# Orthonormal columns built on a second engine beside the Householder steps, and the side work of the rotation spread over other steps

## The diff under test

1. The entries' chunks go over 12 steps instead of 8: of three steps, each gets two of the six matmuls of two chunks. They begin at step 9 instead of 16.
2. The choice of the scaling, 18 VectorE instructions between two reflections, is cut in six pieces that stand beside six reflections, in straight code.
3. GpSimd works out U itself, one column per reflection: from the reflection's coefficients it keeps zu = P times the reflections so far, and writes column j of U by seven instructions, of which two are over 96x192 elements. ScalarE's copy of the next dots now also waits until GpSimd has taken row j (`row_taken`).
4. The inverse of the triangular factor, and the product with P^T, are gone. TensorE waits for GpSimd's last column, turns U in three transposes, and goes on as before. The products for M use four PSUM banks in turn instead of two.

```diff
-                INV = 6
+                spare = [bank(f"spare{k}", ctx) for k in range(2)]
                 KROWS = (P, P, R)
                 tri = sb("tri", [RK, 2, RK], ctx=ctx)
-                pT = sb("pT", [RK, C], ctx=ctx)
                 uT = sb("uT", [RK, C], ctx=ctx)
-                power = sb("power", [RK, 2, RK], ctx=ctx)
-                prod = sb("prod", [RK, RK], ctx=ctx)
-                tmp = sb("tmp", [RK, RK], ctx=ctx)
-                s1 = sb("s1", [RK, 8], ctx=ctx)
+                zu = sb("zu", [QR_P, QR_T, RK], ctx=ctx)
+                u = sb("u", [QR_P, QR_T, RK], ctx=ctx)
+                ucol = sb("ucol", [QR_P, QR_T, RK], ctx=ctx)
+                nvq = sb("nvq", [QR_P, 2], ctx=ctx)
+                nrow = sb("nrow", [QR_P, RK], ctx=ctx)
...
-                AT_ENTRIES, AT_NORM, AT_TERMS, AT_SQUARES = 16, 28, 28, 40
+                NL = 2 + 3 + B
+                AT_ENTRIES, AT_NORM, AT_TERMS, AT_SQUARES = 9, 23, 30, 42
+                CHUNKS = 8
...
+                        sp.dma_start(zu[:, :, :], w["rot_P"].rearrange("(t p) d -> p t d", p=QR_P)).then_inc(loaded.sem, 16)
...
-                        repeat(dve, 0, AT_ENTRIES + 1, lambda j, n, u: reflect(j))
+                        repeat(dve, 0, AT_ENTRIES + 2, lambda j, n, u: reflect(j))
                         dve.wait_ge(w2_loaded.sem, w2_loaded.at(16 * NL))
-                        repeat(dve, AT_ENTRIES + 1, 8, lambda j, n, u: reflect(j, lambda: entries(n, u)))
+                        with dve.Fori(0, CHUNKS // 2) as i:
+                            reflect(3 * i + (AT_ENTRIES + 2), lambda: entries(2 * i, 0))
+                            reflect(3 * i + (AT_ENTRIES + 3), lambda: entries(2 * i + 1, 1))
+                            reflect(3 * i + (AT_ENTRIES + 4))
                         step.n = products = 8
-                        repeat(dve, AT_ENTRIES + 9, AT_NORM - AT_ENTRIES - 9, lambda j, n, u: reflect(j))
-                        dve.wait_ge(grid_in.sem, grid_in.at(16 * B))
...
-                        mark["first"] = step(dve.tensor_tensor(tm4, sq4, eye4, ALU.add))
-                        repeat(dve, AT_NORM, AT_TERMS + 1 - AT_NORM, lambda j, n, u: reflect(j))
+                        AFTER = AT_ENTRIES + 2 + 3 * (CHUNKS // 2)
+                        for j in range(AFTER, AT_NORM + 1):
+                            reflect(j)
+                        def skewed():
+                            dve.wait_ge(grid_in.sem, grid_in.at(16 * B))
+                            product()
+                            tr = two[0:RK, 0:B * RK].rearrange("p (b c) -> p b c", b=B)
+                            step(dve.tensor_tensor(skew[:, :, 0, :], up[:, :, :], tr, ALU.subtract))
+                            step(dve.tensor_scalar(skew[:, :, 1, :], skew[:, :, 0, :], -1.0, None, ALU.mult))
+                            step(dve.tensor_tensor(absA[:, :, :], skew[:, :, 0, :], skew[:, :, 1, :], ALU.max))
+                        def row_sums():
+                            mark["ones"] = step(dve.memset(onesr[:, :], 1.0))
+                            mark["sums"] = step(dve.tensor_reduce(rs[:, :], absA[:, :, :], AX_X, ALU.add))
...
+                        def first_term():
+                            for b in range(B):
+                                step(dve.tensor_scalar(skew[:, b, :, :], skew[:, b, :, :], sc[:, b:b + 1], None, ALU.mult))
+                            step(dve.tensor_scalar(sq4, sk4, 1.0 / TAYLOR, None, ALU.mult))
+                            mark["first"] = step(dve.tensor_tensor(tm4, sq4, eye4, ALU.add))
+                        for n, beside in enumerate((skewed, row_sums, largest, compared, chosen, first_term)):
+                            reflect(AT_NORM + 1 + n, beside)
+                        for j in range(AT_NORM + 7, AT_TERMS + 1):
+                            reflect(j)
                         repeat(dve, AT_TERMS + 1, HORNER, lambda j, n, u: reflect(j, lambda: horner(n)))
...
-                        step(dve.tensor_tensor(tmp[:, :], z[0:RK, 0, :], tri[:, 1, :], ALU.mult))
...
-                        mark["uT"] = step(dve.tensor_scalar(uT[:, :], wide2[0:RK, 0:C], s1[:, 1:2], None, ALU.mult))
+                        mark["uT"] = step(dve.tensor_copy(uT[:, :], wide[0:RK, 0:C]))
                         product()
                         for b in range(B):
-                            mark["g", b] = step(dve.tensor_copy(g_u[:, b, :], (wide if b == 0 else wide2)[0:RK, 0:C]))
+                            mark["g", b] = step(dve.tensor_copy(g_u[:, b, :], spare[b][0:RK, 0:C]))
                         for i in range(3 * B):
                             K = KROWS[i % 3]
                             product()
                             mark["m", i] = step(dve.tensor_copy(m_rot[0:K, i // 3, i % 3, :],
-                                                                (wide if i % 2 == 0 else wide2)[0:K, 0:C]))
+                                                                (wide, wide2, dots, two)[i % 4][0:K, 0:C]))
...
                             act.wait_ge(qr_dots.sem, qr_dots.at(j + 1))
+                            act.wait_ge(row_taken.sem, row_taken.at(j))
...
-                        def entries(c, u):
-                            pe.wait_ge(dve_done.sem, dve_done.at(c - 1))
-                            for t in range(QR_T):
-                                mm = pe.matmul((wide if u % 2 == 0 else wide2)[0:B, :], s_thirds[:, t, :],
-                                               wv[:, t, bass.ds(c, 1), :].rearrange("p o c -> p (o c)"),
-                                               start=t == 0, stop=t == QR_T - 1)
-                            done(mm)
+                        def entry(c, t, into):
+                            if t == 0:
+                                pe.wait_ge(dve_done.sem, dve_done.at(c - 1))
+                            mm = pe.matmul(into[0:B, :], s_thirds[:, t, :],
+                                           wv[:, t, bass.ds(c, 1), :].rearrange("p o c -> p (o c)"),
+                                           start=t == 0, stop=t == QR_T - 1)
+                            if t == QR_T - 1:
+                                done(mm)
...
-                        def with_entries(j, c, u):
-                            products(j)
-                            entries(c, u)
                         repeat(pe, 0, AT_ENTRIES, lambda j, n, u: products(j))
                         pe.wait_ge(w2_loaded.sem, w2_loaded.at(16 * NL))
-                        repeat(pe, AT_ENTRIES, 8, with_entries)
-                        repeat(pe, AT_ENTRIES + 8, AT_NORM - AT_ENTRIES - 8, lambda j, n, u: products(j))
+                        with pe.Fori(0, CHUNKS // 2) as i:
+                            products(3 * i + AT_ENTRIES)
+                            entry(2 * i, 0, wide)
+                            entry(2 * i, 1, wide)
+                            products(3 * i + (AT_ENTRIES + 1))
+                            entry(2 * i, 2, wide)
+                            entry(2 * i + 1, 0, wide2)
+                            products(3 * i + (AT_ENTRIES + 2))
+                            entry(2 * i + 1, 1, wide2)
+                            entry(2 * i + 1, 2, wide2)
+                        for j in range(AT_ENTRIES + 3 * (CHUNKS // 2), AT_NORM + 1):
+                            products(j)
                         pe.wait_ge(grid_in.sem, grid_in.at(16 * B))
                         for b in range(B):
                             mm = pe.transpose(two[0:RK, b * RK:(b + 1) * RK], up[:, b, :], ident[0:RK, 0:RK])
                         done(mm)
+                        products(AT_NORM + 1)
+                        products(AT_NORM + 2)
                         after("sums")
                         done(pe.transpose(wide[0:B, 0:RK], rs[:, :], ident[0:RK, 0:RK]))
+                        products(AT_NORM + 3)
                         after("norm")
                         done(pe.matmul(wide2[0:RK, 0:B], onesr[:, :], bigd[:, :], start=True, stop=True))
-                        after("first")
-                        repeat(pe, AT_NORM, AT_TERMS - AT_NORM, lambda j, n, u: products(j))
+                        for j in range(AT_NORM + 4, AT_TERMS):
+                            products(j)
                         repeat(pe, AT_TERMS, HORNER, lambda j, n, u: with_term(j, n))
                         repeat(pe, AT_TERMS + HORNER, AT_SQUARES - AT_TERMS - HORNER, lambda j, n, u: products(j))
                         pe.wait_ge(g_split.sem, g_split.at(HORNER))
                         repeat(pe, AT_SQUARES, SQUARINGS, lambda j, n, u: with_square(j, n))
                         repeat(pe, AT_SQUARES + SQUARINGS, RK - AT_SQUARES - SQUARINGS, lambda j, n, u: products(j))
-                        after(("power", 0))
-                        done(pe.transpose(wide[0:RK, 0:RK], power[:, 0, :], ident[0:RK, 0:RK]))
-                        after("turned")
-                        for k in range(1, INV):
```

(108 more changed lines are left out.)

## The computation

```python
v = silu(cond) @ W.T + b                 # 2016 entries for each of 2 batch rows
A = zeros(B, 64, 64); A[iu, ju] = v; A[ju, iu] = -v
R = expm(A)                              # per batch row
U, _ = qr(P)                             # P is 288 x 64
z = x @ U
x = x + (z @ R - z) @ U.T                # = x + x @ (U (R - I) U.T)
```

## Where the time went without the edit

| what | us |
|---|---|
| median of 3 runs | 2997.3 (2995.75 to 3005.31) |
| profiled execution, its own time | 3024.96 |
| its span | 3023.2 |
| rotation stage in the timeline, first DMA issue to last eviction | 67.31 to 393.09 |
| one plain reflection inside a hardware loop (start to start of ScalarE's copy, 133.31 to 137.57) | 4.26 |
| one plain reflection in straight code (start to start of v, 200.57 to 204.43) | 3.86 |
| its wait of VectorE between v and the copied dots | 1.62 |

### One profiled run, no edit

How to read it: one execution, slowest core, us unless ns; L and a number is a source line. 1 busy time by engine, 2 the same in 40 slices (tenths; PEclk the granted TensorE clock), 3 DMA queues, 4 the chain that set the end, 5 groups by cost and what they waited for, 6 DMA issues and landing times. The chain is left out here.

```text
span 3023.2 us, 49108 instructions
## 1 busy us (share of the span) xinstructions
PE 2552.2 (84%) x18402; PEld 1683.6 (56%) x18402; DVE 1999.1 (66%) x3862; ACT 1300.8 (43%) x2646; POOL 144.1 (5%) x292
## 2 busy tenths in 40 slices
PE   6477678988995997998899588989895898799788
PEld 3336453345333985335533388989895334533378
DVE  1457658947976645994696665454657895799564
ACT  1000035854883114585488321111114586478521
POOL 0000010000000001001001000000001000100000
PEclk9975577998997998799799799999998799889889
DMA  4200000000001000000000110110000000000100
GB/s 146 49 1 0 0 10 2 17 13 1 9 17 43 1 17 10 5 14 12 1 13 18 40 40 8 32 40 0 1 0 26 1 17 13 1 6 17 48 1 32
DMA packets 46218, 54.32 MB, mean 18 GB/s; under 512 B 21769, under 2 KB 36315, under 8 KB 45744
## 3 DMA queue, kind: packets, MB, share of 16 engines
q1 hardware_dynamic: 46034, 51.83, 6.0%
HBM read 47.93 MB, written 2.70 MB: 17 GB/s over the span
## 5 line engine op out<-in xcount | busy, mean ns | idle before, releaser
L1301 DVE TENSOR_REDUCE mx<-row_ps 128x2 f32<-128x1024 f32 x768 | 918.6, 1220 | 84.6 <-PE row_ps L1204 80.2
L1282 ACT ACTIVATE pr<-cps 128x512 f32<-128x512 f32 x1536 | 825.2, 600 | 167.3 <-PE cps L1223 145.2
L1204 PE MATMUL row_ps<-ks,qs 54*128 54x512 f32 x1536 | 473.4, 499 | 50.9 <-DVE mx L1301 45.3
L1223 PE MATMUL cps<-qs,ks 56*128 56x512 f32 x1536 | 507.9, 491 | 6.5 <-ACT pr L1282 2.9
L1237 PE MATMUL o_ps<-pr,val 128*32 128x256 f32 (+1 forms) x5760 | 485.0, 412 | 0.0
L1223 PEld LDWEIGHTS cps<-qs,ks 56*128 56x128 f32 x1536 | 212.2, 191 | 340.4 <-ACT pr L1282 273.0
L1508 ACT ACTIVATE oT<-up 128x512 f32<-128x512 f32 (+1 forms) x240 | 133.3, 555 | 555.8 <-PE up L799 543.3
L797 PE MATMUL up<-hh,w1h 128*128 (+1 forms) x864 | 249.9, 289 | 66.4 <-DVE w L723 66.4
L1204 PEld LDWEIGHTS row_ps<-ks,qs 54*128 54x128 f32 x1536 | 194.2, 208 | 126.7 <-DVE mx L1301 118.3
L1531 PE MATMUL dn<-w2h,gh 128*128 128x288 f32 x864 | 255.4, 296 | 0.0
L1532 PE MATMUL dn<-w2l,gh 128*128 128x288 f32 x864 | 255.0, 295 | 0.0
(11 more groups left out here) (265 smaller groups left out, 3314.1 us busy)
## 6 DMA issues: line engine op xcount, KB each, us to landing
inv_b<-inv_d SPq DMA_DIRECT2D x168, 64.0 KB, 2.0
w2r<-in_fc_w SPq DMA_DIRECT2D x6, 1296.0 KB
w1r<-in_fc_w SPq DMA_DIRECT2D x12, 576.0 KB
wa<-in_ada_w SPq DMA_DIRECT2D x6, 864.0 KB
wv<-in_rot_W SPq DMA_DIRECT2D x3, 1536.0 KB
sums<-o_sb SPq DMA_DIRECT2D x168, 2.0 KB, 1.8
wqr<-in_qkv_w SPq DMA_DIRECT2D x6, 432.0 KB
w1r<-in_fc_w SPq DMA_DIRECT2D x18, 144.0 KB
```

What stands on the lines that cost most here:

```text
L1204: mm = pe.matmul(row_ps[half][:, h, :], qs[r:r + KD, p, t * P:t * P + P], ks[r:r + KD, p, half * 512:half * 512 + 512], start=True, stop=True)
L1223: pe.matmul(col_ps[n % 3][:, :], ks[r:r + KA, p, kt * P:kt * P + P], qs[r:r + KA, p, qh * 512:qh * 512 + 512], start=True, stop=True).then ...
L1282: act.activation(pr[:, c % 3, e, :], col_ps[n % 3][:, :], ACT.Exp).then_inc(col_free.sem, 1)
L1301: dve.tensor_reduce(mx[:, p % 2, :, t, half], row_ps[half][:, :, :], AX_X, ALU.max).then_inc(rowmax.sem, 1)
```

## Expected

The whole kernel waits for one serial chain of 64 reflections. Savings of 11.4, 5.7 and 10.3 sum to 27.4 us; 1.6 more from straight code is offset by waits and memory sharing: 2970 us, range 2957 to 2986.

## Timing with the edit

The kernel needs nearly the same time, 0.33% less.

The changed kernel takes 2992.5 us (median of 20 runs, 2990.4 to 2997.7), the kernel before 2997.2 us (median of 20, 2995.7 to 3021.4): a ratio of 0.9967, interval 0.9951 to 0.9983. The ratio is not the quotient of the medians, which is 0.9984; it lies near that of the means (3004.2 and 2993.0 us, 0.9963). The forecast was 2970 us; the gain is 4.8 us in the medians and 11.1 us in the means, not 27.

What follows compares the result with a forecast made beforehand.

Steps and rivals of the forecast that it cites:

- Entries: Steps making entries: twelve of 4.92 us replace eight of 6.68 and four plain of 4.26, 11.4 us less.
- Scaling choice: Between two reflections: its six pieces of at most about 1.4 us fit VectorE's 1.62 us waits, 5.7 us less.
- Inverse: Behind the last reflection: GpSimd's last column and three transposes leave about 3 of 13.4 us, 10.3 us less.
- GpSimd keeps up: GpSimd's columns beside the reflections: 2.9 us a column with gaps, under a step.
- The feared pace-setting: Small GpSimd instructions cost 0.3 us more each, a column takes 5 us, all 64 steps follow: about 3015 us.

## Afterwards

### Why the prediction was wrong

The forecast was 2970 us, 27.4 us less: 11.4 from the entries, 5.7 from the scaling choice, 10.3 from the inverse, and nothing lost to GpSimd. Measured were 2992.5 against 2997.2 us.

1. **Entries: the step that failed.** The forecast said that a step with entries takes 6.68 us, that twelve steps of two thirds take 4.92 each in place of eight, and that this saves 11.4 us. The new steps came out as said, at 4.98 us; what failed is the price of the old ones. It was read from one execution in which TensorE stayed at 1.2 GHz for seven and a half of the eight steps (5.28 us for six matmul records). In a second trace of the same kernel it went to 2.4 GHz in the fourth step, the records fell to 2.74 us and the steps to 3.75 to 4.20 us. The earlier it rises, the less there is to save. This is the main cause: spread over twelve steps, with four records back to back instead of six, the entries stayed at 1.2 GHz in all three traces of such kernels, 4.98 us a step. Against the first trace this saves 9.2 us. But spreading the entries alone, in the kernel before, gave 3009.4 us against 3003.0 in the medians, a ratio of 1.0002 (0.9981 to 1.0023): nothing gained over all runs, and about 10 us lost against the group of short executions (2998 to 3001 us in those runs). No execution of that group was traced; that they rise in the first steps is an estimate: from the second trace (3009.1 us), three steps of 3.75 us instead of 6.68 give 3000. This nearly closes the sum of the medians: about 15.5 us gained from scaling and inverse (below), less 10, is 5.5, and 4.8 were measured.

2. **It is the level, not the amount of work.** With the entries put back into eight steps, and the rest of the change kept, TensorE rose in the first of them in the trace, and the stage was 8.4 us shorter than with twelve (291.5 against 299.9 us; the median of the runs was 2988.4 us). With twelve steps and a third, useless matmul in each it rose as well, and the traced stage was 9 us shorter in spite of the added work, though only five of its 12 runs were that much faster.

3. **A warning was in the table of the profile before.** The profiled execution's own time was 3024.96 us, 27.7 above the median of the runs, and the forecast took its rows as those of the median run. Its traced stage did shrink by 25.9 us (325.8 to 299.9), and nothing of that was lost behind it: outside the stage the two traces took 2697.4 and 2693.3 us. A gain read from a trace holds for executions like that trace, and it was taken from the median of the others: fourteen of the 20 runs of the kernel before were 20 to 29 us shorter than the traced one.

4. **Scaling choice: right but for 1 us.** The forecast was that all 5.7 us leave the chain, because six pieces of at most 1.4 us fit into VectorE's waits. The steps that took the pieces are 4.02 us long instead of 3.86 (mean of the first five), so about 4.7 us are gained; the sixth piece took 1.72 us.

5. **Inverse: right.** 10.3 us were forecast from GpSimd's columns in place of the inverse; from the end of the last reflection to the eviction of U^T it was 13.9 us and now is 3.1, so 10.8 us. With the entries in eight steps, scaling and inverse together are worth a ratio of 0.9951 (0.9925 to 0.9976), that is 7 to 23 us of 3003, where the forecast's two terms were 16; this takes it that both kernels rise alike, which 12 runs do not settle.

6. **GpSimd keeps up: right.** Forecast were 2.9 us a column; measured are 2.8 from its first to its last instruction. The feared pace-setting, in which every step waits for GpSimd, did not come: in all 64 steps TensorE's dots, and not GpSimd, were the last that ScalarE's copy waited for. Plain steps in the loop are as long as before, straight ones 0.10 us longer; in the kernel with the entries alone spread, without GpSimd's columns, they stayed at 3.86. The change comes with GpSimd's columns, then, but by what way no run shows.

What is open: when TensorE rises. Executions of one kernel differ from each other in it, and no run here shows what decides it in a single one. The Trainium skill's page "TensorE: Matmul & The Clock Gate", Part 1, says that the default state is the throttled one, that activity releases it, and that the point at which it happens varies from run to run; the traces agree, with the rise in the fourth step of eight in one execution of the kernel before and in the eighth in another.

### What to carry to other kernels

Before a gain is read from a trace, its own time is held against the other runs; where it stands far from the median, the rows that differ between executions have to be found first, by a second trace. Work on TensorE that is spread thinner, to fit into gaps, can cost more than the same work in larger blocks: here TensorE reached the upper level in all four traces with six records in a row, though in different steps, and in none of the three with four. A spread that gives up the good case also gives up the bad one: the changed kernel's runs lie within 8 us, those of before within 27.

### What the hardware showed that I had not expected

The granted clock can't be read before its first change. These are stretches of the second trace of the kernel before: entries at 0.88 us a record, entries at 0.46, and plain steps behind (columns: span, busy times and counts, PEclk, DMA share, GB/s):

```profile
142.00:160.00 18.00, 18.00 (x34) 4.41 (x32) 7.74 (x41) 0.95 (x6) 0.00 (x0) 1.00 0.01 1
...
167.00:182.00 15.00, 14.33 (x54) 4.54 (x52) 10.68 (x57) 1.33 (x8) 0.00 (x0) 1.00 0.00 0
184.00:200.00 16.00, 6.05 (x29) 4.54 (x29) 9.43 (x57) 1.00 (x6) 0.00 (x0) 0.56 0.02 2
```

The column says 1.00 for both of the first two, while the records differ by a factor of two; it falls only when TensorE goes back down. In the changed kernel's trace it says 1.00 up to the stage's end, though a step's six dots take 1.22 us there, as they do at 0.50 in the kernel before. The 1.00 that was given above for 150 to 190 us of the first trace is no sign of full speed, then: the records there took 0.88 us. So a run that never rises in the stage shows the higher mean clock: all 32 runs of the changed kernel have 0.917 to 0.921, 11 of the 12 with the entries over twelve steps alone 0.919 to 0.921, and of the 52 later runs of the kernel before the twelve at 0.919 to 0.922 all lie at the upper end (3017.7 to 3021.6 us), while those at 0.883 to 0.886 reach from 2995.7 to 3022.4, three of them above 3018. The durations of equal matmuls are the safe reading.

Second: TensorE was busy for 59.78 of 60 us in the changed kernel's entry steps and still did not rise (its timeline says so step by step), while it did rise in the first step of the traced run with the third matmul, six records in a row. A busy share of nearly one does not tell which level the engine runs at.

```profile
110.00:170.00 60.00, 59.78 (x144) 20.50 (x144) 30.96 (x167) 3.98 (x24) 30.66 (x88) 1.00 0.00 0
```
